# A Perceiver block on one core: order of masks, maxima, loads and feed-forward steps changed

### Which function is being tuned?

```python
def cross(q, kv, lens):           # 16 heads of 64; queries and keys RMS-normed per head
    qh = rms_norm(heads(q @ Wq), q_norm_w)
    kh = rms_norm(heads(kv @ Wk), k_norm_w)
    scores = where(arange(s) < lens, qh @ kh.T / sqrt(64), -1e9)
    return merge(softmax(scores) @ heads(kv @ Wv)) @ Wo

def self_attn(x):                 # 16 heads, causal, with biases
    q, k, v = x @ w_qkv + b_qkv
    return merge(softmax(q @ k.T / 8 - 1e9 * (1 - causal)) @ v) @ w_out + b_out

def ffn(x):                       # act_qdq: one scale per whole tensor, max|x| / 32767
    x = act_qdq(x)
    up = act_qdq(x @ lpbq_dequant(w_up).T)        # 512 -> 1536
    gate = act_qdq(x @ lpbq_dequant(w_gate).T)
    sig = fixed_qdq_u16(sigmoid(gate))
    gate = act_qdq(gate * sig)
    o = act_qdq(gate * up)
    return o @ lpbq_dequant(w_down).T             # 1536 -> 512

x = x + cross(layernorm(x), ctx, lens)
x = x + self_attn(layernorm(x))
x = x + ffn(layernorm(x))
```

### What was edited?

In cross attention the mask of a chunk is made by DVE at the end of a slot before the one whose scores need it, and most query loads are issued four slots sooner. In self attention the maxima of tiles 10 and 11 move ahead of the low halves of the values that they stood behind, the negated maxima get four buffers, three of the feed-forward's weight loads move behind the last transposes, and the third output tile is split one step later. In the feed-forward POOL makes the first gate integer tile, DVE rather than ACT keeps the last `up` tile, the maximum of `up` is put together in fewer steps behind the last tile, the matmuls without use are placed anew, and the signs of a product tile are put on behind the split of the tile ahead of it.

```diff
@@ -39,8 +39,9 @@
 SIDES = DRAINED + 8
 S_FIRST, S_EVERY, S_BATCH = 5, 4, 14
 X_AT = (-1, 11, 15, 19)
-Q_LOAD = 5
+Q_LOAD, Q_LOAD_KEPT = 5, 1
 BQK_AT = 52
+MASKS_AT = SCORE_LAG
 FREE_AT = 120
 X0_AT = (2, 4, 5)
 Q_AT = {2: (0, 0), 18: (1, 0), 22: (2, 0), 26: (3, 0), 31: (0, 1), 35: (1, 1), 39: (2, 1), 43: (3, 1)}
@@ -324,6 +325,11 @@
             return X_AT.index(slot - lag) if slot - lag in X_AT else None
+        def masked_chunk(slot):
+
+            b, at = divmod(slot - MASKS_AT, 2 * CHUNKS * GROUPS)
+            return (b, at // 2) if 0 <= b < B and at % 2 == 0 and at < 2 * CHUNKS else None
+
         def pair_of_scores(slot):
             if slot == SCORE_LAG + 1:
@@ -387,6 +393,13 @@
             if i < 2:
                 return (g["w_gate"], g["w_up"])[i][k * P:(k + 1) * P, :]
             return g["w_down"][k // (KF // KD) * P:(k // (KF // KD) + 1) * P, k % (KF // KD) * D:(k % (KF // KD) + 1) * D]
+
+        def q_unit_loaded(slot):
+
+            u, at = divmod(slot - Q_LOAD_KEPT, 8)
+            if at == 0 and 0 < u < B * GROUPS and u != GROUPS // 2:
+                return u
+            return GROUPS // 2 if slot == 8 * (GROUPS // 2) + Q_LOAD else None
         @block.sync
         def _(sp):
@@ -441,8 +454,8 @@
                 if (m := q_unit(7, slot)) is not None:
                     sp.wait_ge(q_turned_in, 16 * (m + 1))
                     sp.dma_start(g["q_kept"][Q_UNITS[m][0], Q_UNITS[m][1]], q_turned).then_inc(q_out, 16)
-                u, at = divmod(slot - Q_LOAD, 8)
-                if at == 0 and 0 < u < B * GROUPS:
+                u = q_unit_loaded(slot)
+                if u is not None:
                     wait(sp, s_done, CHUNKS * (u - QS + 1))
                     b, group = u // GROUPS, u % GROUPS
                     if u == GROUPS // 2:
@@ -719,12 +732,6 @@
                     u, k, h = m // 8, m % 8 // 2, m % 2
                     head, b = 2 * u + h, u // GROUPS
                     if u % GROUPS == 0 and h == 0:
-
-                        if m == 0:
-                            dve.wait_ge(ready, 1 + 2 * VS)
-                        wait(dve, s_max_done, m)
-                        nc.vector.tensor_scalar(mask[:, k, :], key_no[:, :], left[:, b, k:k + 1], NEG, ALU.is_ge,
-                                                ALU.mult).then_inc(mask_done, 1)
                         dve.wait_ge(mask_done, CHUNKS * b + k + 1)
                     dve.wait_ge(s_done, m // 2 + 1)
                     if m == 0:
@@ -769,6 +776,13 @@
                                                    ALU.mult).then_inc(norm_done, 1)
                 if slot == 6:
                     left_of_batches()
+                if (at := masked_chunk(slot)) is not None:
+                    b, k = at
+                    if at == (0, 0):
+                        dve.wait_ge(ready, 1 + 2 * VS)
+                    wait(dve, s_max_done, 8 * (GROUPS * b - 1) + 2 * k + 2)
+                    nc.vector.tensor_scalar(mask[:, k, :], key_no[:, :], left[:, b, k:k + 1], NEG, ALU.is_ge,
+                                            ALU.mult).then_inc(mask_done, 1)
                 if (b := x_batch(0, slot)) is not None and b:
                     x_moments(b)
                 if (b := x_batch(2, slot)) is not None and b:
@@ -976,7 +990,7 @@
         bv_row = [t[:, :, :].rearrange("p h e -> p (h e)") for t in o_n]
         bv_parts = sb("bv_parts", [P, E], F16, c)
         b_out = sb("b_out_rows", [P, D], F32, c)
-        q_max, neg_max = ([sb(f"{n}{i}", [P, 4], F32, c) for i in range(2)] for n in ("att_max", "att_neg_max"))
+        q_max, neg_max = ([sb(f"{n}{i}", [P, 4], F32, c) for i in range(m)] for n, m in (("att_max", 2), ("att_neg_max", 4)))
         rec = [sb(f"att_rec{i}", [P, 2, 4], F32, c) for i in range(2)]
         stats = sb("att_stats", [P, len(NORMS), 6], F32, c)
         last_stats = sb("att_last_stats", [P, 2, 6], F32, c)
@@ -1056,12 +1070,12 @@
             o_turned(0)
             for n in range(8, 16):
                 p_turned(n)
-                weights_turned([n - 8])
-                if n in (9, 10, 12, 14, 15):
-                    o_turned((9, 10, 12, 14, 15).index(n) + 1)
+                weights_turned([n - 8] if n < 13 else [])
+                if n in (9, 11, 12, 14, 15):
+                    o_turned((9, 11, 12, 14, 15).index(n) + 1)
             o_turned(6)
             o_turned(7)
-            weights_turned(range(8, 16))
+            weights_turned(range(5, 16))
             sp.wait_ge(ring_done, at["v", 3, 1] + 1)
             weights_turned(range(16, 24))
@@ -1118,8 +1132,8 @@
             o_low(0)
             for n in range(8, 16):
                 p_low(n)
-                if n in (9, 10, 12, 14, 15):
-                    o_low((9, 10, 12, 14, 15).index(n) + 1)
+                if n in (9, 11, 12, 14, 15):
+                    o_low((9, 11, 12, 14, 15).index(n) + 1)
             root(2)
             o_low(6)
             o_low(7)
@@ -1320,7 +1334,7 @@
                 act.wait_ge(neg_done, n + 1)
                 for i in range(4):
                     nc.scalar.activation(probs[n % 4][:, i, :], probs[n % 4][:, i, :], ACT.Exp, scale=SCALE,
-                                         bias=neg_max[n % 2][:, i:i + 1]).then_inc(exp_done, 1)
+                                         bias=neg_max[n % 4][:, i:i + 1]).then_inc(exp_done, 1)
                 act.wait_ge(exp_done, 4 * (n + 1))
                 wait(act, pt_in[n % 3], 16 * (n // 3))
                 nc.scalar.activation(p_parts[n % 3][:, 0, :], probs[n % 4][:, :, :].rearrange("p h k -> p (h k)"),
@@ -1362,8 +1376,8 @@
             o_high(1)
             powers(10)
             high_v(2, 0)
+            powers(11)
             o_high(2)
-            powers(11)
             high_v(2, 1)
             powers(12)
             o_high(3)
@@ -1456,8 +1470,8 @@
                     nc.vector.tensor_tensor_reduce(probs[n % 4][:, i, :], score_bank(n % 4)[:, i * P:(i + 1) * P], causal[:, :], 1.0,
                                                    LOWEST, ALU.add, ALU.max, q_max[n % 2][:, i:i + 1]).then_inc(max_done, 1)
                 dve.wait_ge(max_done, 4 * (n + 1))
-                wait(dve, exp_done, 4 * (n - 1))
-                nc.vector.tensor_scalar(neg_max[n % 2][:, :], q_max[n % 2][:, :], -SCALE, LN_P_UP, ALU.mult,
+                wait(dve, exp_done, 4 * (n - 3))
+                nc.vector.tensor_scalar(neg_max[n % 4][:, :], q_max[n % 2][:, :], -SCALE, LN_P_UP, ALU.mult,
                                         ALU.add).then_inc(neg_done, 1)
             def divided(n):
@@ -1507,12 +1521,12 @@
             divided(0)
             maxed(8)
             maxed(9)
+            maxed(10)
             low_v(1, 1)
             divided(1)
-            maxed(10)
+            maxed(11)
             low_v(2, 0)
             divided(2)
-            maxed(11)
             low_v(2, 1)
             maxed(12)
             maxed(13)
@@ -1545,7 +1559,7 @@
     I16, U16 = mybir.dt.int16, mybir.dt.uint16
     UNIT = 1.0 / 65536.0
     GATE, ACTED, UP, PRODUCT = range(4)
-    EARLY, READY = (1, 5), 10
+    LATER = {5: 10, 7: 11}
     BARE_TILES = tuple(range(1, KF))
     BARE = {k: i for i, k in enumerate(BARE_TILES)}
     SIGN = -2 ** 31
@@ -1567,19 +1581,20 @@
         tops = sb("tops", [P, 4, KF], F32, c)
         mine, tq, scale, inv, raw_inv = (sb(n, [P, 4], F32, c) for n in ("mine", "top_q", "f_scale", "f_inv", "f_raw_inv"))
         one = sb("one", [P, 4], F32, c)
-        last_top = sb("last_top", [P, 1], F32, c)
+        last_top, up_top = sb("last_top", [P, 1], F32, c), sb("up_top", [P, 1], F32, c)
         y_scale = sb("y_scale", [P, 1], F32, c)
         both = sb("both", [P, 1], F32, c)
...
 oi_done, oh_done, ol_done, down_done, rows_done, sent = sems(c, "oi_done f_oh_done f_ol_done down_done rows_done sent")
         spread = bank[0]
         ring = (bank[6], bank[7], bank[2], bank[3])
@@ -1603,6 +1618,8 @@
                 pool.wait_ge(sig_done, k + 1)
                 wait(pool, act_done, k - 1)
                 nc.gpsimd.tensor_scalar(sig_i[k % 2][:, :], sig[k % 2][:, :], 65536.0, None, ALU.mult).then_inc(sigi_done, 1)
+            pool.wait_ge(raw_done, 2)
+            nc.gpsimd.tensor_scalar(gate_i[:, 0, :], gate_raw[:, 0, :], raw_inv[:, ACTED:ACTED + 1], None, ALU.mult).then_inc(gi_pool_done, 1)
         @block.tensor
         def _(pe):
@@ -1639,13 +1656,15 @@
                         lambda k, m=m: between(m, k)).then_inc(y_done, 1)
             top_spread(UP)
             busy(bank[1], WARM_PRODUCT)
+            pe.wait_ge(raw_done, 3)
+            busy(bank[1], WARM_PRODUCT)
             for k in range(KF - 1):
                 pe.wait_ge(prod_done, k + 1)
-                busy(bank[1], WARM_PRODUCT)
+                busy(bank[1], WARM_PRODUCT if k < KF // 2 else 2)
             top_spread(PRODUCT)
-            busy(bank[1], 5)
-            pe.wait_ge(oi_done, 1)
-            busy(bank[1], 1)
+            busy(bank[1], 4)
```

(52 more changed lines are left out.)

### What did one profiled run look like?

One profiled execution on the slowest core, in us unless ns is written; L12 is line 12 of the kernel. 1 busy time (PEld: TensorE's weight loads), 2 busy tenths in 40 slices (PEclk: granted clock), 3 DMA queues, 4 the chain that ended last, 5 costly groups with the idle time before them and its releaser, 6 DMA issues. The chain is left out here.

```text
span 1178.7 us, 29367 instructions
## 1 busy us (share of the span) xinstructions
PE 1135.0 (96%) x10784; PEld 867.6 (74%) x10784; DVE 836.7 (71%) x1948; ACT 738.6 (63%) x1335; POOL 854.2 (72%) x745
## 2 busy tenths in 40 slices
PE   7999999999999999999999999999999999899978
PEld 5777778877788788788888888788887678554433
DVE  7778777798767678777667787666676645653685
ACT  6366666776666668667667776666766537612761
POOL 3599899888889888788889878889897732420600
PEclk9999999999999999999999999999999999999989
DMA  8679989999999999999999998999999934795000
GB/s 233 154 137 199 213 177 199 205 225 213 196 204 195 197 196 226 228 192 198 210 190 199 210 236 175 195 205 186 207 186 198 260 86 85 151 230 107 1 1 36
DMA packets 560573, 210.36 MB, mean 178 GB/s; under 512 B 506800, under 2 KB 525232, under 8 KB 560432
## 3 DMA queue, kind: packets, MB, share of 16 engines
q1 hardware_dynamic: 538544, 168.64, 77.6%
q10 hardware_dynamic: 21888, 39.86, 11.9%
HBM read 66.79 MB, written 23.07 MB: 76 GB/s over the span
## 5 line engine op out<-in xcount | busy, mean ns | idle before, releaser
L153 PE MATMUL pair<-arena 128*128 128x256 f16 x2048 | 560.1, 274 | 10.2 <-DVE arena L681 7.7
L155 PE MATMUL pair<-arena 128*128 128x256 f16 x2048 | 559.0, 273 | 0.0
L154 PE MATMUL pair<-arena 128*128 128x256 f16 x2048 | 558.9, 273 | 0.0
L523 POOL TENSOR_TENSOR p_parts<-probs,p_parts 128x512 f16<-128x512 f32 x256 | 313.0, 1227 | 33.8 <-ACT p_parts L630 32.9
L734 DVE CUSTOM_DVE_ANT_0 probs<-bank,mask 128x512 f32<-128x512 f32 x256 | 174.9, 684 | 143.4 <-PE bank L895 133.9
L533 POOL TENSOR_TENSOR k_rinv<-k_ms,half_neg 128x8 f32<-128x8 f32 x128 | 211.3, 1651 | 85.7 <-DVE k_ms L749 85.3
L153 PEld LDWEIGHTS pair<-arena 128*128 128x128 f16 x2048 | 200.1, 98 | 84.3 <-issue 51.3
L630 ACT ACTIVATE p_parts<-probs 128x512 f16<-128x512 f32 x256 | 161.0, 629 | 143.9 <-DMA pt<-p_parts 134.7
L155 PEld LDWEIGHTS pair<-arena 128*128 128x128 f16 x2048 | 200.6, 98 | 23.6
L154 PEld LDWEIGHTS pair<-arena 128*128 128x128 f16 x2048 | 200.6, 98 | 20.8
L607 ACT ACTIVATE probs<-probs,neg_max 128x512 f32<-128x512 f32 x256 | 183.0, 715 | 8.8 <-DVE neg_max L743 8.7
(11 more groups left out here) (310 smaller groups left out, 1719.2 us busy)
## 6 DMA issues: line engine op xcount, KB each, us to landing
raws<-in_ctx_t_dram SPq DMA_DIRECT2D x58, 256.0 KB, 3.9
side_kept<-side_parts ACTq DMA_DIRECT2D x40, 256.0 KB, 4.6
arena<-side_kept SPq DMA_DIRECT2D x40, 256.0 KB, 4.5
w_kept<-ffn_turned ACTq DMA_DIRECT2D x36, 256.0 KB, 3.1
side_raw<-in_w_qkv_dram ACTq DMA_DIRECT2D x24, 256.0 KB, 3.5
arena<-w_kept SPq DMA_DIRECT2D x24, 256.0 KB, 4.5
pt<-p_parts SPq DMA_TRANSPOSE x240, 4.3
ffn_raw<-in_w_gate_dram ACTq DMA_DIRECT2D x12, 256.0 KB, 4.0
```

Source lines behind the costliest of these rows:

```text
L153: nc.tensor.matmul(to, x_hi[k], w_hi[k], start=(k == 0), stop=False)
L154: nc.tensor.matmul(to, x_hi[k], w_lo[k], start=False, stop=False)
L155: mm = nc.tensor.matmul(to, x_lo[k], w_hi[k], start=False, stop=(k == n - 1))
L523: nc.gpsimd.tensor_tensor(p_parts[n % PTS][:, 1, :], probs[n % PROBS][:, :], p_parts[n % PTS][:, 0, :], ALU.subtract).then_inc(p_lo_done, 1)
```

### What were the times without the change?

| | before |
|---|---|
| time, median of 3 runs | 1182.61 us (1180.34 to 1183.07) |
| the profiled execution's own time | 1180.47 us |
| its span | 1178.7 us |
| PE busy | 1135.0 us (96%) |
| DVE busy | 836.7 us (71%) |
| ACT busy | 738.6 us (63%) |
| POOL busy | 854.2 us (72%) |
| PE busy, 200 to 800 us (cross attention) | 592.5 of 600 us |
| PE busy, 1000 to 1030 us (self attention) | 25.5 of 30 us, granted clock 0.94 |
| PE busy, 1125 to 1145 us (feed-forward, maxima) | 13.9 of 20 us, granted clock 0.83 |
| PE idle ahead of the cross-attention scores (L895) | 5.7 us, of which 3.1 behind DVE's maxima |

### Faster or slower?

The kernel now needs 1.0% less time.

The changed kernel takes 1169.04 us (median of 4, 1167.77 to 1173.56), the kernel before 1182.19 us on the same chip (1180.34 to 1183.07): ratio 0.9899, 95% interval 0.988 to 0.9917, 12 us faster (9.8 to 14.2; the medians differ by 13.2). Timed again later beside other kernels it gave 0.9883 (0.9862 to 0.9903).

A forecast was written before the change was run, and what follows sets the result against it. Attention was taken as bound by TensorE, the feed-forward around its maxima by a chain of DVE, ACT and a spreading matmul. Terms of 2.2 + 0.5 + 1.6 + 0.5 + 0.5 = 5.3 us off 1182.6, shaded to 4.9, gave 1177.7 us, range 1173.5 to 1181.5.

The forecast's parts named there:

- Self attention: TensorE's waits of 2.8 and 1.7 us: earlier maxima, fewer loads between transposes and more buffers return about half, 2.2 us.
- The weight loads and buffers: Self attention: fewer weight loads between transposes and more buffers, counted with earlier maxima in one gain of 2.2 us.
- Cross attention: At most the 3.1 us behind DVE's maxima could return; masks and earlier queries were to give perhaps 0.5 us.
- 1.6 + 0.5 + 0.5: Feed-forward: 1.6 us at the maximum of `up`, 0.5 from fewer matmuls without use, 0.5 from an earlier first split.
- the kept tile: Maximum of `up`: the kept tile fills DVE's 0.58 us gap and cancels the gain of the shorter combination.
- The signs: Product in the feed-forward: DVE splits the first integer tile late, behind sign work; 0.5 us to be gained.
- The matmuls without use: Product's maximum: queued ahead of the spread, they make DVE wait 1.07 us; two instead of three per late tile return 0.5.
- The other side: Masks and earlier query loads disturb cross attention, later weights delay the feed-forward: about 1186 us; slower by over 0.3%, chance 0.05.

The follow-up runs named there:

- the self-attention part: The kernel before with the new self-attention order, four negated-maximum buffers and later weight loads alone: ratio 0.9963 (0.9942 to 0.9984), 4.4 us faster.
- the feed-forward part: The kernel before with the feed-forward changes alone: ratio 0.9963 (0.9943 to 0.9983), 4.4 us faster.

### Why was the prediction right in direction and too small?

The outcome is 12 us. Its main causes: in self attention the new order together with the three later weight loads, 5.6 us in the traces (the order alone gave 1.5); in the feed-forward shorter waits around two maxima, 2.1 to 2.9 us; and in cross attention the earlier query loads, 2.5 to 5 us. The prediction summed 5.3 us and shaded to 4.9, 1177.7 us with a range down to 1173.5; 1169.0 lies below. Two terms failed, self attention's and cross attention's, by 3.4 and by 2 to 4.5 us.

**Self attention, forecast 2.2 us, measured 5.6 (wrong).** The step that failed was to count two waits of TensorE, 1.7 and 2.8 us, to grant half of them, and to put nothing down for the half clock behind them. Self attention takes 105.9 us in the changed kernel and 111.5 us in five traces with the old program (before's own trace had 112.3). Of the 5.6 us, 3.8 are the waits and about 1.6 the half clock. Four things were missing.

- Both waits hung on one order. The maxima of tile 11 stood behind a division, its powers behind a split, the next high half of the values behind the powers, and the next division behind that. With the maxima moved alone the stage still took 109.2 us; with the powers moved too, nothing but order changed, the second wait was 0.7 us and the first gone. Of 4.5 us, 3.8 came back, not 2.2.
- The order alone is not enough. With it, and the weight loads where they were, TensorE next waited 2.3 us for the last probability tile, 3.4 us of half clock followed, and the stage took 110.0 us. With the three loads moved as well it took 105.9.
- The profile named a transposing DMA as what ended the second wait. In the program the matmul behind it needs tile 8, whose transpose was issued at 1010.1 us and had landed at 1013.2, over 11 us before it started at 1024.70; the division that it also waits for started at 1023.86 and took 0.69 us. In ten traces, of either order, this wait ended 0.13 to 0.14 us behind that division:

```profile
1010.11 1.23 SPq L1034 DMA_TRANSPOSE att_pt<-att_parts  x1
```

```profile
1023.86 0.69 DVE L1469 TENSOR_TENSOR att_o_n<-pair,att_rec 128x512 f32<-128x512 f32 x1
```

- Behind the two waits TensorE ran 3.4 us at the lower of its two clock levels, 1.2 in place of 2.4 GHz (granted clock 0.50), which costs about 1.6 us. The page before showed it, as 0.94 over 1000 to 1030 us, and the sum left it out. Filling the waits with matmuls without use, no order changed, kept the granted clock at 1.00 and made the stage 1.65 us shorter up to the division of output tile 6. The Trainium skill, TensorE: Matmul & The Clock Gate, section "HAM oscillation — how this bites in real kernels", tells of a kernel whose waits for DMA between groups of matmuls bring the clock down. The trace agrees in kind, with waits of 1.7 and 2.8 us and matmuls between them; with the maxima moved alone a single wait of 2.4 us was followed by half clock too.

**The weight loads and buffers, counted in the same term (right for one, wrong for the other).** With the three loads put back in the changed kernel, self attention took 2.5 us longer, a wait of 2.4 us for the last probability tile. But that wait was not there before the change: the loads matter only once the order is faster. Two negated-maximum buffers in place of four, with the loads in their new place, gave 105.85 us, the same as four.

**Cross attention, forecast 0.5 us, measured 2.5 to 5 (wrong).** The term was built on the 3.1 us that TensorE stood behind DVE's maxima. These did not move: 3.2 us after. The step that failed was to leave out the 2.4 us that stood beside them under the name issue: they are waits for the query load, and each of the five ended 0.09 us behind the landing of one. With the loads issued one slot later than before the kernel was 65 us slower (ratio 1.0546), and in its trace, of an execution of 1267.8 us, those waits grew to 58.6 us. With the loads four slots sooner they are absent in all nine traces; with the loads put back in the changed kernel it took 3.8 us more. The masks alone gave a ratio of 0.9989 (0.997 to 1.0008). Waits named issue hold 1.5 to 4.8 us in the eight traces with the old loads, 2.9 on average; whether the loads give more than these waits is not settled. Half clock is not shown to add to it: within cross attention, from 100 to 900 us, it appears in two of the eight traces with the old loads and in two of the nine with the earlier ones.

**Feed-forward, forecast 1.6 + 0.5 + 0.5 = 2.6 us, measured 2.1 to 2.9 (right, one term in part by luck).** It is 2.1 us between the two profiled kernels (113.6 to 111.5), and 2.6 to 2.9 against four other traces of the old feed-forward (114.0 to 114.1). From the spread of `up`'s maximum to the first integers it took 2.62 us before and 1.02 after, 1.6 less, with two tiles off ACT; but the spread itself comes 0.1 us later in the stage, and 0.4 us in the changed kernel's own trace, where half clock fell ahead of it. So the kept tile hides in DVE's gap all but 0.1 us. The signs: 0.5 us, shown by putting them back. The matmuls without use, whose queue held up the spread of the product's maximum: the wait for it went from 1.07 to 0.65 us between the two profiled kernels, but with the old placing put back in the changed kernel it was 1.64 us and the stage 1.0 us longer. The prediction read this term off one wait of 1.07 us, and that was the shortest of nine traces, which go up to 2.41; how long it is goes with when half clock ends, since the same 33 matmuls took 8.8 us before and 10.1 in the longest case, and the prediction had no term for that.

**The other side.** Of the ways to 1186 us, disturbed cross attention and late weights, none came: TensorE waited for no weight load after 960 us. The fear was not idle in kind, since the same loads one slot later cost 65 us.

### What carries over to other kernels?

When TensorE shows a wait, list from the program what its semaphores need and check each landing time; a named DMA may only have landed at the same moment, and "issue" ahead of a matmul may be a load that arrives just in time. Matmuls without use keep the clock up, but a run of them is a queue in front of the next needed matmul, and half clock lengthens it: the same 33 took 8.8 to 10.1 us here. Moving one instruction ahead often frees the next one in another engine's program, so follow the chain to the second wait, add the time at half clock behind both, and look in the DMA issuer's own program for what will be late next. A load that lands just in time has a steep side: moving it one slot later cost 65 us, moving it four slots sooner gave about 4.

### What did the runs show of the hardware?

- TensorE falls to granted clock 0.50 behind waits that are short: 3.4 us of it began 0.1 us behind a wait of 2.8 us, with another of 1.7 us that ended 7 us earlier. One wait alone was enough in the kernel with the maxima moved: 2.4 us, with 3.4 us at 0.50 from 0.2 us behind it.
- The same wait does not always cost the clock: TensorE idles 2.24 us near the end of cross attention in all eighteen traces, with half clock behind it in seven (among them the self-attention part, the feed-forward part and the maxima alone) and not in eleven (among them before and after). This is a part of why executions of the kernel before range over 1176 to 1189 us: 20 of them at a mean granted clock of 0.996 average 1181.7 us, six at 0.991 average 1187.1.
- In the old feed-forward half clock lasted 6.8 us in six traces (the kernel before among them) and 10.2 us in three of the four with a shorter self attention; in the changed kernel 3.4 us. Where it lasts 10.2 us the old feed-forward takes 0.4 to 0.9 us more.
- A wait that the profile names issue ended 0.09 us behind the landing of a DMA in all 31 cases looked at, five in the kernel before and 26 with the loads a slot late. A transposing DMA that lands 0.01 us before a matmul starts was named for a wait that a DVE division had ended.
- A transposing DMA of a probability tile took 3.3 us from issue to landing in the changed kernel and 4.8 us in the changed kernel with its three weight loads put back; SyncE was busy 1.26 us with issuing it in both.
